# Row statistics moved from VectorE to ScalarE, with a new order of the search, the products and the layers

## The diff under test

The row sums of every layer norm come from an accumulator of the addition on VectorE (`accum_out`), and the sums of squares from an ACTIVATE with Square on ScalarE (`deviations`); the BATCH_NORM statistics are gone. The low parts of the scaled weights are made in one VectorE operation for each row, without the f32 copy. The second group's parts of x and of x times adj have buffers of their own. The first bias is added on ScalarE during the search, into `t_sb`, and no longer on GpSimd. Of the second layer's sums, two rows in four have their high parts made on GpSimd. The search starts tile 2 while tile 3 is not there yet, and keeps a distance of three steps between them. `product(2, 3)` moves from ahead of the first spread to behind the third layer of group 0, and the order of the layers' calls changes on all engines.

```diff
...
-        xw_hi, xw_lo = yt_hi[:, 0], yt_hi[:, 1]
+        xw_hi, xw_lo = [yt_hi[:, 0], ht_hi[0]], [yt_hi[:, 1], ht_lo[0]]
         u_hi = part_of_arena([P, G, N], F16)
         u_lo = part_of_arena([P, G, N], F16)
+        x_hi, x_lo = [x_hi, u_hi], [x_lo, u_lo]
...
-        M_BANK = [bank[7], bank[3], bank[4], bank[7]]
+        M_BANK = [bank[7], bank[3], bank[4], bank[0]]
         last_use = {q % XA: q for q in range(NGA)}
-        SHIFT_BANK = bank[6]
-        XW_BANK = [bank[0], bank[6]]
+        SHIFT_BANK = [bank[7], bank[7], bank[6], bank[6]]
+        XW_BANK = [bank[0], bank[6], bank[2]]
         MIX_BANK = [bank[1], bank[2]]
+        FIRST_MIX_BANK = [bank[1], bank[3], bank[4], bank[5]]
         WIDE_BANK = [bank[3], bank[4], bank[0]]
...
-        MIX_ORDER = ([("A", 0, b) for b in ROWS] + [("A", 1, 0), ("A", 1, 1)] + [("B", 0, b) for b in ROWS]
-                     + [("A", 1, 2), ("A", 1, 3)] + [("C", 0, b) for b in ROWS]
+        MIX_ORDER = ([("A", 0, b) for b in ROWS] + [("A", 1, 0)] + [("B", 0, b) for b in ROWS]
+                     + [("A", 1, 1), ("A", 1, 2)] + [("C", 0, b) for b in ROWS] + [("A", 1, 3)]
                      + [(stage, g, b) for stage, g in (("B", 1), ("C", 1), ("K", 0), ("K", 1)) for b in ROWS])
         mix_at = lambda stage, g, b: MIX_ORDER.index((stage, g, b))
...
-        split_at = lambda layer, g, b: SPLIT_ORDER.index(("AB"[layer], g, b))
-        low_on_dve = lambda stage, g, b: b == G - 1 and (stage, g) != ("B", 1)
-        low_at = lambda layer, g, b: [row for row in SPLIT_ORDER if low_on_dve(*row) == low_on_dve("AB"[layer], g, b)].index(
-            ("AB"[layer], g, b))
+        hi_on_pool = lambda row: row[0] == "B" and row[2] < 2
+        low_on_dve = lambda row: row[2] == G - 1 or (row[0] == "B" and row[2] >= 2)
+        hi_at = lambda row: [r for r in SPLIT_ORDER if hi_on_pool(r) == hi_on_pool(row)].index(row)
+        low_at = lambda row: [r for r in SPLIT_ORDER if low_on_dve(r) == low_on_dve(row)].index(row)
+        DEV_ORDER = MIX_ORDER
+        dev_at = lambda layer, g, b: DEV_ORDER.index(("ABCK"[layer], g, b))
...
-            product(2, 1, triangle=False, some=range(2))
-            count_found()
-            product(2, 1, triangle=False, some=range(2, T))
             eng.wait_ge(prod_used, 2 * T)
             eng.wait_ge(adj_made, 2)
             xw(0, 0)
             xw(0, 1)
+            xw(0, 2)
+            count_found()
+            product(2, 1, triangle=False)
+            degrees()
             product(2, 2, triangle=False, some=range(2))
-            degrees()
+            spread_degrees()
             product(2, 2, triangle=False, some=range(2, T))
-            product(2, 3, triangle=False, some=range(1))
-            spread_degrees()
-            product(2, 3, triangle=False, some=range(1, T))
-            xw(0, 2)
+            eng.wait_ge(prod_used, 2 * T + 2)
             spread_first((0, 1))
-            xw(0, 3)
+            eng.wait_ge(prod_used, 2 * T + 3)
             spread(0, 2)
             xw(1, 0)
             spread(0, 3)
             xw(1, 2)
             spread(1, 0)
             xw(1, 3)
+            shift(1, 0)
+            for b in ROWS:
+                mix(1, 0, b)
             spread(1, 1)
-            mix(1, 0, 0)
-            eng.wait_ge(xwlo_done, NG * G)
-            shift(1, 0)
-            for b in range(1, G):
-                mix(1, 0, b)
             spread(1, 2)
-            spread(1, 3)
             shift(2, 0)
             for b in ROWS:
                 mix(2, 0, b)
-            eng.wait_ge(prod_used, 3 * T)
+            spread(1, 3)
+            product(2, 3, triangle=False)
             turn_h(0, 0)
             turn_h(0, 1)
+            shift(1, 1)
+            for b in ROWS:
+                mix(1, 1, b)
+            turn_h(0, 2)
+            turn_h(0, 3)
             eng.wait_ge(prod_lo, 2 * T)
             yt(GRAV, 0, 0)
             yt(GRAV, 0, 1)
-            turn_h(0, 2)
-            turn_h(0, 3)
-            shift(1, 1)
-            for b in ROWS:
-                mix(1, 1, b)
+            eng.wait_ge(prod_used, 3 * T)
...
+            def x_and_bias(g, b):
+                if g == 0:
+                    eng.wait_ge(w_lo, 3 * T)
+                else:
+                    eng.wait_ge(prod_done, T)
+                eng.wait_ge(small_in, 96)
+                eng.activation(t_sb[g][:, b, :], x_in[g][:, b, :], ACT.Identity, bias=bias0_col[:, :],
+                               scale=1.0).then_inc(xb_done, 1)
...
-            def deviations(b):
-                eng.wait_ge(mean_done, b + 1)
-                eng.activation(x_in[1][:, b, :], t_sb[1][:, b, :], ACT.Square, bias=neg_mean[:, b:b + 1], scale=1.0,
-                               accum_out=dev_sum[:, b:b + 1]).then_inc(dev_done, 1)
+            def deviations(layer, g, b):
+                n = dev_at(layer, g, b)
+                eng.wait_ge(mix_used, mix_at("ABCK"[layer], g, b) + 1)
+                if n >= len(squares):
+                    eng.wait_ge(dev_done, n - len(squares) + 1)
+                eng.activation(squares[n % 2], t_sb[g][:, b, :], ACT.Square, bias=row_sum[:, g, layer, b:b + 1], scale=-float(N),
+                               accum_out=dev_sum[:, g, layer, b:b + 1]).then_inc(dev_done, 1)
...
-            for d in range(2):
-                product_hi(2, d, m_hi, M_SCALE)
+            for b in ROWS:
+                x_split(1, b)
+            product_hi(1, 0, pl_hi, P_SCALE)
+            x_and_bias(0, 0)
+            product_hi(1, 1, pl_hi, P_SCALE)
+            x_and_bias(0, 1)
+            product_hi(1, 2, pl_hi, P_SCALE)
+            x_and_bias(0, 2)
+            product_hi(1, 3, pl_hi, P_SCALE)
+            x_and_bias(0, 3)
+            x_and_bias(1, 0)
...
             eng.wait_ge(adj_made, 2)
+            deviations(0, 0, 0)
             sum_split(0, 0, 0)
+            deviations(0, 0, 1)
             sum_split(0, 0, 1)
             xw_split(1, 0)
+            deviations(0, 0, 2)
             sum_split(0, 0, 2)
             xw_split(1, 1)
+            deviations(0, 0, 3)
             sum_split(0, 0, 3)
+            root_of("ln0", 0)
             xw_split(1, 2)
-            root_of("ln0", 0)
             weights_split(1, 0)
             xw_split(1, 3)
+            deviations(0, 1, 0)
             sum_split(0, 1, 0)
+            for b in ROWS:
+                deviations(1, 0, b)
+            sum_split(1, 0, 2)
+            root_of("ln1", 0)
+            sum_split(1, 0, 3)
+            weights_split(2, 0)
+            deviations(0, 1, 1)
             sum_split(0, 1, 1)
+            deviations(0, 1, 2)
+            sum_split(0, 1, 2)
             for b in ROWS:
-                sum_split(1, 0, b)
-            root_of("ln1", 0)
-            weights_split(2, 0)
-            sum_split(0, 1, 2)
-            sum_split(0, 1, 3)
+                deviations(2, 0, b)
             root_of("ln2", 0)
+            deviations(0, 1, 3)
             h_rows(0)
...
-            finish(0, 1)
-            keep(0)
-            keep(1)
+            upper_end(0)
+            upper_end(1)
+            for t in (0, 1):
+                part_at_end(t)
+                largest_below(t)
+            spread_of(2)
+            for stage in (rank, pick_out, keep):
+                stage(0)
+                stage(1)
+            guess(2)
             add_kept(1)
-            begin(2, 3)
-            for k in range(STEPS):
-                narrow(2, 3, k)
-            finish(2, 3)
+            def step_alone(t, k):
+                for stage in (count_above, choose_move, take_move):
+                    stage(t, k)
+            step_alone(2, 0)
+            step_alone(2, 1)
+            spread_of(3)
+            step_alone(2, 2)
+            guess(3)
+            for k in range(STEPS - 3):
+                for stage in (count_above, choose_move, take_move):
+                    stage(2, k + 3)
+                    stage(3, k)
+            upper_end(2)
+            count_above(3, 2)
+            part_at_end(2)
+            choose_move(3, 2)
+            largest_below(2)
+            take_move(3, 2)
+            rank(2)
+            count_above(3, 3)
+            pick_out(2)
+            choose_move(3, 3)
+            keep(2)
+            take_move(3, 3)
+            add_kept(2)
+            step_alone(3, 4)
+            upper_end(3)
+            part_at_end(3)
+            largest_below(3)
+            rank(3)
+            pick_out(3)
             judge()
-            keep(2)
+            keep(3)
             gather()
-            add_kept(2)
-            keep(3)
             add_kept(3)
-            ready("sum")
-            eng.sem_inc(rows_kept, 1)
...
+                total = row_sum[:, g, layer, b:b + 1]
...
-                                             scalar=1.0 / (XW_SCALE * AN_SCALE), in1=x_in[g][:, b, :],
-                                             op0=ALU.mult, op1=ALU.add).then_inc(mix_used, 1)
```

(222 more changed lines are left out.)

131 lines of the change are left out of this document (39 added, 92 removed).

## What the kernel has to compute

```python
def adaptive_graph(x, weight, bias):            # x: (N=512 nodes, B=64 rows, L=128)
    xn = x / maximum(norm(x, axis=-1), 1e-12)
    sim = einsum("nbl,mbl->nm", xn, xn) / B      # one 512x512 matrix from all 64 rows
    A = sim kept at the 153 largest non-self entries of each row, else 0
    dinv = rsqrt(A.sum(axis=0))
    An = dinv[:, None] * A * dinv[None, :]
    return einsum("sd,sbl->dbl", An, einsum("nbl,lo->nbo", x, weight)) + bias

x = layernorm(x + adaptive_graph(x, adj, bias0))            # x: (64, 128, 512), norm over 512
x = layernorm(x + einsum("bnf,nm->bmf", x, adj * adj) + bias1)
x = layernorm(x + einsum("bnf,nm->bmf", x, adj * adj) + bias2)
z_l, z_g, v = x @ W_lang.T, x @ W_grav.T, x @ W_V.T
K = gate * row_normalised(relu(cosine(z_l)) * adj, no diagonal) \
    + (1 - gate) * row_normalised(exp(-dist2(z_g) / (2 sigma^2)) * adj, no diagonal)
x = layernorm(x + (K @ v) @ W_O.T)
```

## The kernel as it stood

| | |
|---|---|
| time, median of 3 runs | 313.72 us (313.49 to 345.91) |
| profiled execution | 313.17 us |
| its span on the slowest core | 311.5 us (cores 307.4 to 311.5) |
| TensorE matmul busy | 268.3 us, 86% |
| VectorE busy | 253.0 us, 81% |
| ScalarE busy | 154.0 us, 49% |
| GpSimd busy | 146.5 us, 47% |
| chain that ended last, whole span | PE 56%, DVE 31%, ACT 7%, issue 3%, DMA 2%, POOL 1% |
| granted TensorE clock, mean of the core | 0.962 of full speed |

### Profiler output for the unedited kernel

One profiled execution on the slowest core, in us unless ns is written; L12 is line 12 of the kernel. 1 busy time (PEld: TensorE's weight loads), 2 busy tenths in 40 slices (PEclk: granted clock), 3 DMA queues, 4 the chain that ended last, 5 costly groups with the idle time before them and its releaser, 6 DMA issues.

```text
span 311.5 us, 5684 instructions; the slowest of 8 cores (307.4 to 311.5 us)
## 1 busy us (share of the span) xinstructions
PE 268.3 (86%) x2076; PEld 177.2 (57%) x2076; DVE 253.0 (81%) x617; ACT 154.0 (49%) x312; POOL 146.5 (47%) x193
## 2 busy tenths in 40 slices
PE   0298999999999999999969997945989997899980
PEld 0275777777777789996636553313435563456430
DVE  0889999999999626997997878998789567667984
ACT  2647757766776773017414654525542425222263
POOL 2465776886786899217303994512320212101421
PEclk9999999999999999999988999995899997999995
DMA  6989643653560440053000000000000000000033
GB/s 137 348 246 288 234 177 136 191 215 137 163 206 37 137 137 4 0 149 124 2 2 1 0 2 0 0 2 0 1 1 2 0 2 0 0 2 0 3 132 138
DMA packets 7580, 26.13 MB, mean 84 GB/s; under 512 B 896, under 2 KB 1024, under 8 KB 5632
## 3 DMA queue, kind: packets, MB, share of 16 engines
q1 hardware_dynamic: 7552, 25.76, 25.4%
HBM read 23.66 MB, written 2.10 MB: 83 GB/s over the span
## 4 chain that ended last, share of the span: by engine, by line
PE 56%; DVE 31%; ACT 7%; issue 3%; DMA 2%; POOL 1%; DVEq 0%; ACTq 0%
PE bank L492 11%; PE bank L484 8%; PE bank L497 6%; PE bank L494 6%; PE bank L471 6%; PE bank L472 5%; PE bank L473 5%; PE bank L495 4%; DVE arena L1643 3%; DVE stats L1578 3%; DVE ss L1218 3%; DVE ws_hi L1321 2%; DMA h_sb<-x_turned 2%; DVE t_sb L1559 1%; ACT ws_hi L1036 1%
## 5 line engine op out<-in xcount | busy, mean ns | idle before, releaser
L492 PE MATMUL bank<-arena 128*128 128x512 f16 (+3 forms) x256 | 70.4, 301 | 1.4 <-DVE arena L1248 1.4
L494 PE MATMUL bank<-arena 128*128 128x384 f16 (+1 forms) x192 | 52.6, 274 | 0.0
L497 PE MATMUL bank<-arena 128*128 128x384 f16 (+1 forms) x192 | 52.6, 274 | 0.0
L484 PE MATMUL bank<-ident,y_f 128*128 128x128 f32 x256 | 39.8, 280 | 13.4 <-POOL y_f L1926 13.4
L495 PE MATMUL bank<-arena 128*128 128x128 f16 x256 | 49.6, 220 | 0.0
L1248 DVE TENSOR_TENSOR arena<-bank,arena 128x512 f16<-128x512 f32 x64 | 42.6, 682 | 4.8 <-ACT arena L901 4.7
L1218 DVE TENSOR_REDUCE ss<-t_sb 128x8 f32<-128x1024 f32 x32 | 38.7, 1211 | 8.5 <-ACT t_sb L889 8.5
L901 ACT ACTIVATE arena<-bank 128x512 f16<-128x512 f32 x64 | 37.6, 590 | 4.7 <-PE bank L484 4.7
L484 PEld LDWEIGHTS bank<-ident,y_f 128*128 128x128 f32 x256 | 30.8, 145 | 14.1 <-issue 12.3
L471 PE MATMUL bank<-arena 128*128 128x512 f16 (+1 forms) x100 | 31.9, 335 | 2.2 <-DVE arena L1635 0.9
L495 PEld LDWEIGHTS bank<-arena 128*128 128x128 f16 x256 | 25.1, 98 | 12.7 <-issue 0.4
(11 more groups left out here) (274 smaller groups left out, 674.4 us busy)
## 6 DMA issues: line engine op xcount, KB each, us to landing
o_sb<-x_turned SPq DMA_DIRECT2D x3, 1024.0 KB, 9.4
t<-x_turned SPq DMA_DIRECT2D x3, 1024.0 KB, 8.4
wg_both<-x_turned SPq DMA_DIRECT2D x3, 1024.0 KB, 5.9
wl_both<-x_turned SPq DMA_DIRECT2D x3, 1024.0 KB, 6.0
h_sb<-x_turned SPq DMA_DIRECT2D x3, 1024.0 KB, 6.4
arena<-x_own SPq DMA_DIRECT2D x2, 1024.0 KB, 8.4
h_sb<-x_turned SPq DMA_DIRECT2D x2, 512.0 KB, 7.0
o_sb<-L_gnn_W_grav SPq DMA_DIRECT2D x1, 1024.0 KB, 6.3
```

The costliest lines, as they stand in the source:

```text
L484: last = eng.transpose(XT_BANK[n % len(XT_BANK)][:, c], xn_f[:, b, c], ident[:, :])
L492: last = eng.matmul(S_BANK[t][:, r], hi[:, c], hi[:, r], start=first, stop=False)
L494: eng.matmul(S_BANK[t][:, off], hi[:, c], lo[:, off], start=False, stop=False)
L497: last = eng.matmul(S_BANK[t][:, off], lo[:, c], hi[:, off], start=False, stop=False)
```

## Forecast, written ahead of the run

The prediction took the small layers' chain, not TensorE, to bind between 192 and 216 us. It summed 8 (group 0's layers), 1 (group 1) and 1.5 (search) to about 10.5 us off 313.7: 303.2 us, range 298.5 to 308.5.

## On the chip

New time over old: 0.9871, so faster.

The changed kernel takes 308.65 us (308.14 to 309.92) against 313.29 us for the kernel before: 0.9871 of it, with a 95% interval of 0.9846 to 0.9897. It is 4.6 us faster where 10.5 were forecast, and 0.15 us above the top of the range.

What follows compares the result with a forecast made beforehand.

Steps and rivals of the forecast that it cites:

- What bounds the kernel between 192 and 216 us is the layers' chain, not TensorE: 192 to 216 us: the small layers' chain was taken to bind, with PE busy 14.3 of 24 us and DVE 21.8.
- Some 15 us of statistics leave VectorE, less 4 us for accumulators and low parts: Both groups' three layers: 24 statistics at about 0.6 us leave VectorE, less about 2 us for accumulators, 2 for low parts.
- Each of group 0's three chained layers gives 1.5 to 3 us, 8 us in all: Group 0's three chained layers: each was to shorten by 1.5 to 3 us, bringing group 0's rows about 8 us earlier.
- The products behind group 0's rows then run at the full clock, and group 1 saves another 1 us: Behind group 0's rows: products at full clock, where PE lost 2 us at 0.77; group 1's layers save 1 us more.
- The search gives 1.5 us: Search: tile 2's steps fill VectorE's idle 2.15 us, lone steps cost about 1, count wait may shrink; 1.5 us net.
- Each square just behind its sum: ScalarE, busy 15 of 32 us, was to take the squares in parallel, each just behind its VectorE sum.
- the way to the other side: ScalarE's queue holds roots and weights behind squares in 24 places, 0.6 us each: 10 us more, 324 us; over 2% slower 0.04.

## Afterwards

### Why the prediction was wrong

The main cause of the measured outcome: taking the variances from VectorE is worth about 6 us, the rest of the change without it is 2.4 us slower than the kernel before, and about 4.3 us that the change could have had as well are lost in one wait of TensorE that the new order creates. With the statistics back on VectorE and all else as changed, cores at full clock take 311.4 instead of 305.25 us (309.0 in the kernel before). With only the parts of the first two gravity products of group 0 taken out of PSUM earlier, they take 300.75 instead of 305.05 us, and the kernel 304.55 against 308.63 us on the same chip. The forecast was 303.2 us.

- *What bounds the kernel between 192 and 216 us is the layers' chain, not TensorE.* This held. TensorE's wait for group 0's rows fell from 6.5 to 2.0 us, and the end came 4.5 us earlier with TensorE's busy time unchanged (268.3 and 267.4 us).
- *Some 15 us of statistics leave VectorE, less 4 us for accumulators and low parts.* Between 165 and 240 us VectorE's busy time fell from 64.70 to 53.68 us, by 11.0, what the forecast comes to; over the whole span it fell by 18.3 us and ScalarE's rose by 21.3. The size was right; busy time was not what ended the stage.
- *Each of group 0's three chained layers gives 1.5 to 3 us, 8 us in all.* This step was mis-sized: group 0's third norm came 5.1 us earlier, and 1.1 us of that was there when the graph's scaling began, so the layers gave 4.0 us instead of 8. The first layer's last sum came 1.8 us earlier, the way from it to the second layer's shift took 2.4 us less (9.46 to 7.10), the third layer 1.0 us less (7.24 to 6.21), but the second took 10.02 us instead of 9.94. There VectorE waits 0.98 us behind its last sum for the last square, one small operation of the root's refinement took 1.12 instead of 0.16 us beside GpSimd, and between the scaled weights and the next shift stand a low part and two sums of group 1 where one sum stood. With the statistics on VectorE the second layer took 10.48 and the third 7.68 us (shift to norm), so the move alone brought 0.5 and 1.5 us there.
- *The products behind group 0's rows then run at the full clock, and group 1 saves another 1 us.* This is the step that failed outright. From group 0's third norm, 5.1 us earlier, to the end, 4.5 us earlier, group 1 lost 0.6 us. Its second layer came 10.8 us earlier, some 2.8 us of it, by the count of matmuls and transposes, because work had been moved behind it, and then TensorE stood still for 2.9 us: the first gravity product's low part was put behind the scaling of group 1's weights, and the fourth product needs its bank. The clock fell behind the wait, and nine matmuls took 1.7 us more. Nor did the full clock come: it was 0.79 from 208 to 216 us (0.59 before) and 0.88 from 216 to 224 us (0.77 before). The forecast asked when group 0's rows would be there, and not which copy frees the banks of the products that use them; that TensorE's work would nearly fill the time was taken for granted.
- *The search gives 1.5 us.* It gave about 1 us, by another way. Two lone steps did fill the idle time, but the count of found rows did not come earlier (160.44 to 161.08 us, on a core whose search of the first pair had ended 0.8 us later, 132.99 against 132.20). The graph's scaling began 1.1 us earlier (170.02 to 168.92). With the search put back alone, cores at full clock took about 0.9 us more.
- *Each square just behind its sum; and, as the way to the other side, ScalarE's queue holding up roots and weights at the price of 10 us.* The squares did not keep up. VectorE waited for the last of them 0.98 us in group 0's second layer and 1.95 us in its third, where two squares and two high parts of group 1 stood ahead in ScalarE's queue and group 0's first square began 1.0 us after its sum (201.47 against 200.44 us). So the way was real in two places, with 2.9 us of waits in all, and not at the price of 10 us.

The direction was right and the gain was less than half of the forecast. With the two products' parts ahead of the weights the same change took 304.55 us, within 1.4 us of the forecast. A forecast met in that way would have been partly luck: group 0's layers still give half of what was forecast, and group 1 makes up for it.

### What to carry to other kernels

When a chain is shortened, follow the resource that the engine behind it needs next: here each product needs a PSUM bank, and copies of 0.6 us set a few places too late on an in-order queue cost 4.3 us. Statistics moved off a busy engine are worth what stands behind them in its queue: here about 2 us in the norms of the group in front, and about 3 in the stretch where a bank's release was waited for. The engine that takes them over must also have its queue free when the sums come. And compare single cores as well as the slowest one: the effect of a reordering can be plain on the cores at full clock while the kernel's time says nothing.

### What the runs showed of the hardware that was not expected

A short idle stretch can cost more than itself. On the changed kernel's slowest core TensorE's windows read

```profile
216.00:218.00 2.00, 2.00 (x11) 0.94 (x10) 1.68 (x5) 1.97 (x8) 0.00 (x0) 1.00 0.00 0
218.00:220.00 2.00, 0.53 (x3) 0.03 (x1) 1.62 (x7) 2.00 (x6) 0.00 (x0) 1.00 0.00 0
220.00:222.00 2.00, 0.56 (x3) 0.32 (x4) 2.00 (x5) 0.67 (x2) 0.00 (x0) 1.00 0.01 4
222.00:224.00 2.00, 2.00 (x7) 0.71 (x5) 0.49 (x1) 0.00 (x0) 0.00 (x0) 0.53 0.00 0
224.00:226.00 2.00, 2.00 (x7) 0.77 (x6) 0.00 (x0) 0.09 (x1) 0.00 (x0) 0.61 0.00 0
226.00:228.00 2.00, 2.00 (x11) 0.91 (x10) 0.69 (x1) 0.51 (x1) 0.00 (x0) 1.00 0.00 0
```

The clock (third value from the end) stays at 1.00 through the idle time and falls to about half, 1.2 GHz, under the work that follows. So it was on seven of the eight cores of this profile, with waits of 2.9 us; on core 6, with one of 2.7 us, the clock read 1.00 from 216 to 232 us. The Trainium skill, "TensorE: Matmul & The Clock Gate", section "What's actually happening", calls the throttled state the default, from which activity releases the engine; the rows agree that under work the clock came back to 1.00, from 226 us on.

A tiny VectorE operation can last as long as a GpSimd operation that began before it. In the changed kernel's timeline of all engines, in the second layer of group 0:

```profile
193.98 1.66 POOL L2029 TENSOR_TENSOR arena<-t_sb,arena 128x512 f16<-128x512 f32 x1
...
194.55 1.12 DVE L1642 TENSOR_TENSOR r_t<-r 128x4 f32<-128x4 f32 x1
195.70 0.16 DVE L1643 TENSOR_TENSOR r_t<-r_t,half_var 128x4 f32<-128x4 f32 x1
```

The operation on four columns ends at 195.67 us and GpSimd's at 195.64; alone it takes 0.16 us. The Trainium skill, "SBUF — State Buffer", section "SBUF: two separate sides", describes a port pair that either a VectorE operation with two inputs in SBUF or a GpSimd operation holds for the whole instruction, whichever starts first, while the other waits; these rows agree with it. Here it fell on the chain and cost about 1 us.

A ScalarE square with an accumulator moves on by 0.70 us a row (201.47, 202.17, 202.88), against 0.67 for VectorE's sum of the same row, so a run of squares falls 0.03 us a row behind the sums that feed it.
